# The bias of the values, carried through the output product in two cross attentions

**Profiler page.** How to read it: one execution, slowest core, us unless ns; L and a number is a source line. 1 busy time by engine, 2 the same in 40 slices (tenths; PEclk the granted TensorE clock), 3 DMA queues, 4 the chain that set the end, 5 groups by cost and what they waited for, 6 DMA issues and landing times.

```text
span 3882.6 us, 68005 instructions
## 1 busy us (share of the span) xinstructions
PE 3061.0 (79%) x27044; PEld 2415.5 (62%) x27044; DVE 2048.8 (53%) x4881; ACT 1337.2 (34%) x3077; POOL 645.0 (17%) x512
## 2 busy tenths in 40 slices
PE   6997475787999997498788786834873769999996
PEld 3665464565887876355566664634862548787884
DVE  4566402555666666723467664552434655555554
ACT  1111032223444444411344442203431225555452
POOL 2332102001222323000000000022003002222232
PEclk9998698888999999798789897956985979999998
DMA  3000274002000000000100000023311010000000
GB/s 85 1 1 30 91 251 145 13 2 67 14 10 9 14 10 24 24 15 0 29 17 13 17 6 11 2 74 97 102 52 44 2 56 9 13 9 13 9 5 26
DMA packets 94151, 136.95 MB, mean 35 GB/s; under 512 B 14898, under 2 KB 72186, under 8 KB 93712
## 3 DMA queue, kind: packets, MB, share of 16 engines
q1 hardware_dynamic: 87696, 124.65, 10.2%
q0 software_dynamic: 6144, 7.96, 0.8%
HBM read 116.44 MB, written 18.02 MB: 35 GB/s over the span
## 4 chain that ended last, share of the span: by engine, by line
PE 57%; issue 16%; DVE 13%; POOL 5%; ACT 5%; DMA 3%; POOLq 1%; SPq 1%; ACTq 0%; DVEq 0%
PE bank L380 38%; PE bank L1553 4%; PE scores L1527 3%; PE scores L1150 3%; PE bank L1539 2%; PE bank L1948 2%; DVE neg_max L1203 1%; PE scores L1139 1%; PE bank L1179 1%; DVE o L614 1%; POOL rstd L244 1%; POOL L_expert_in L897 1%; POOL gathered L913 1%; POOL o L649 1%; PE scores L1916 1%
## 5 line engine op out<-in xcount | busy, mean ns | idle before, releaser
L1801 POOL TENSOR_TENSOR probs<-probs,softmax_small 100x722 f32<-100x722 f32 x256 | 353.0, 1399 | 892.7 <-DVE softmax_small L1737 892.7
L380 PE MATMUL bank<-Wv_hi,context_hi_lo 128*128 128x512 f32 (+3 forms) x960 | 321.7, 383 | 45.8 <-DVE context_hi_lo L1673 35.5
L380 PE MATMUL bank<-context_hi_lo,Wk_hi 128*128 128x362 f32 x1152 | 316.9, 356 | 3.7 <-DVE probsT L2097 3.7
L244 POOL TENSOR_TENSOR rstd<-rstd,minus_half 100x4 f32<-100x4 f32 x56 | 56.8, 1014 | 1368.3 <-DVE rstd L231 1368.0
L380 PEld LDWEIGHTS bank<-context_hi_lo,Wk_hi 128*128 128x128 f32 x1152 | 200.7, 189 | 44.4 <-DVE probsT L2097 4.7
L380 PEld LDWEIGHTS bank<-Wv_hi,context_hi_lo 128*128 128x128 f32 (+1 forms) x960 | 174.4, 186 | 83.2 <-issue 52.6
L1539 PE MATMUL bank<-ident,probs 100*128 100x100 f32 (+1 forms) x1536 | 174.8, 257 | 27.9 <-DVE kT L1696 14.3
L308 PE MATMUL bank<-ident,xn 100*128 100x100 f32 x384 | 58.1, 313 | 170.0 <-ACT xn L251 98.2
L1539 PEld LDWEIGHTS bank<-ident,probs 100*128 100x128 f32 (+1 forms) x1536 | 157.9, 151 | 54.8 <-DVE kT L1696 19.2
L380 PE MATMUL bank<-context_hi_lo,Wk_lo 128*128 128x362 f32 x576 | 189.3, 329 | 0.0
L1642 ACT ACTIVATE probs<-probs,softmax_small 100x361 f32<-100x361 f32 x256 | 150.0, 589 | 101.7 <-DVE softmax_small L1726 101.7
(11 more groups left out here) (391 smaller groups left out, 7231.5 us busy)
## 6 DMA issues: line engine op xcount, KB each, us to landing
w<-in_L_ffn_W SPq DMA_DIRECT2D x32, 1024.0 KB, 6.3
contextT<-in_ctxT SPq DMA_DIRECT2D x64, 361.0 KB, 3.0
w<-in_L_ffn_moe_w SPq DMA_DIRECT2D x16, 1024.0 KB, 9.4
L_expert_in<-zero SPq DMA_DIRECT2D x8, 500.0 KB
expert_in<-L_expert_in SPq DMA_DIRECT2D x8, 500.0 KB
L_expert_out<-expert_out SPq DMA_DIRECT2D x8, 500.0 KB
L_xattn_Wq<-in_L_xattn_Wq SPq DMA_DIRECT2D x2, 1024.0 KB
L_xattn_Wo<-in_L_xattn_Wo SPq DMA_DIRECT2D x2, 1024.0 KB
```

The source lines that it names most:

```text
L244: pool.tensor_tensor(rstd, rstd, k.minus_half[0:T, 0:GB], ALU.pow).then_inc(self.s["rstd_done"], 1)
L380: ins = pe.matmul(out, lhsT, rhs, start=(i == 0), stop=(i == len(pairs) - 1))
L1801: pool.tensor_tensor(p, p, inv.unsqueeze(2).broadcast_to([T, 2, S2]), ALU.mult).then_inc(normalised.tick(), 1)
```

**Timings so far.**

| what | value |
|---|---|
| time, median of 3 runs | 3880.21 us (3871.34 to 3884.03) |
| profiled execution, its own time | 3883.89 us |
| profiled execution, span | 3882.6 us |
| mean granted TensorE clock | 0.887 of full speed |
| busy: TensorE matmul | 3061.0 us (79%) |
| busy: VectorE | 2048.8 us (53%) |
| busy: ScalarE | 1337.2 us (34%) |
| the values tile of the layer 1 cross-attention | written from 909.7 to 1499.1 us |
| the values tile of the layer 2 cross-attention | written from 1903.7 to 2294.4 us |

**Task.**

```python
q, k, v = norm(x) @ Wq + bq, ctx @ Wk + bk, ctx @ Wv + bv
p = softmax(q @ k.T * scale)          # for every one of the 16 heads; each row of p sums to 1
x = x + (p @ v) @ Wo + bo
```

**Change tried.** The bias of the values no longer takes part in making the values. It is loaded as columns (128 partitions, one column for each 128 features) instead of as a row copied to 128 partitions. At the start of each of the two stages TensorE multiplies it, broadcast to 100 tokens, by the output weight, into one PSUM bank, and VectorE adds that bank to the output bias. The values are then copied from PSUM to SBUF by ScalarE, in the place in ScalarE's order where `ahead` calls `values`; VectorE no longer has a step for them.

```diff
 # wide_attention
-            bv, bv_loaded = s.row(tag + "_bv", P)
+            bv, bv_loaded = s.plain(tag + "_bv_columns")
...
             k.cur.tensor_rest(one)
+            if biased:
+                pe.wait_ge(*bv_loaded.at(1))
+                pe.wait_ge(*wo_loaded.at(1))
+                bank = one.claim(pe, "out_bias")
+                gemm(pe, bank.t[0:T, 0:D], [(bv[:, c:c + 1].broadcast_to([P, T]), wo[:, c, :]) for c in range(FC)]
+                     ).then_inc(bank.full, 1)
             pe.wait_ge(*wq_loaded.at(1))
...
 # wide_attention, scalar(): the copy that was there for the stage without biases serves both
             def values(b, kc, lo, i):
-                if biased:
-                    return
                 k0, kn = KEY_CHUNKS[kc]
                 act.wait_ge(*one.full(("v", b, i)))
...
 # wide_attention, vector()
-            def values(b, kc, lo, i):
-                if not biased:
-                    return
...
-                dve.tensor_tensor(v[b % 2][0:kn, kc, lo:lo + BANK], one.tile(("v", b, i))[0:kn, :],
-                                  bv[0:kn, lo:lo + BANK], ALU.add).then_inc(one.free(("v", b, i)), 1)
...
             k.cur.vector_rest()
+            if biased:
+                dve.wait_ge(*bo_loaded.at(1))
+                dve.wait_ge(*one.full("out_bias"))
+                dve.tensor_tensor(bo[0:T, :], bo[0:T, :], one.tile("out_bias")[0:T, 0:D], ALU.add
+                                  ).then_inc(one.free("out_bias"), 1)
+                dve.wait_ge(*one.emptied("out_bias"))
...
-                    ahead(n + i, queries, keys, values, context)
+                    ahead(n + i, queries, keys, lambda b, kc, lo, i: None, context)
 # narrow_attention: the same load, product and addition at the start, and in scalar()
+            def values(b, kc):
+                kn, key = KEY_CHUNKS[kc][1], ("v", b, kc)
+                act.wait_ge(*one.full(key))
+                if kc == 0 and b >= 2:
+                    act.wait_ge(*one.full(("heads", DC * (b - 2) + DC - 1)))
+                if kc == 0 and b == 0:
+                    act.wait_ge(*v_zeroed.at(2))
+                act.activation(v[b % 2][0:kn, kc].rearrange("p a (s d) -> p a s d", d=HD)[:, :, 0::3, :],
+                               one.tile(key)[0:kn, 0:D].rearrange("p (a e d) -> p a e d", e=2, d=HD), ACT.Copy
+                               ).then_inc(one.free(key), 1)
...
-                    ahead(n + i, queries, keys, lambda b, kc: None, context)
+                    ahead(n + i, queries, keys, values, context)
 # narrow_attention, vector()
-            def values(b, kc):
...
-                dve.tensor_tensor(v[b % 2][0:kn, kc].rearrange("p a (s d) -> p a s d", d=HD)[:, :, 0::3, :],
-                                  by_head(one.tile(key)[0:kn, 0:D]), by_head(bv[0:kn, :]), ALU.add
-                                  ).then_inc(one.free(key), 1)
...
-                    ahead(n + i, queries, keys, values, context)
+                    ahead(n + i, queries, keys, lambda b, kc: None, context)
```

More of the change, by code:

```diff
@@ L1756, in out @@
                 if biased:
-                    if b == 0:
-                        dve.wait_ge(*bo_loaded.at(1))
                     dve.tensor_tensor(k.x[0:T, b, :], k.x[0:T, b, :], bo[0:T, :], ALU.add).then_inc(bo_added.tick(), 1)
@@ L1955, in out @@
                 pe.wait_ge(*one.emptied(("heads", DC * b + DC - 1)))
-                if b == 0:
-                    pe.wait_ge(*wo_loaded.at(1))
                 gemm(pe, bank.t[0:T, 0:D], [(oT[b % 2][:, c, :], wo[:, c, :]) for c in range(DC)]).then_inc(bank.full, 1)
             k.cur.tensor_rest(one)
+            pe.wait_ge(*bv_loaded.at(1))
+            pe.wait_ge(*wo_loaded.at(1))
+            bank = one.claim(pe, "out_bias")
+            gemm(pe, bank.t[0:T, 0:D], [(bv[:, c:c + 1].broadcast_to([P, T]), wo[:, c, :]) for c in range(DC)]
+                 ).then_inc(bank.full, 1)
             pe.wait_ge(*wq_loaded.at(1))
@@ L3323, in lay_out @@
     for tag in ("L1_xattn", "L2_xattn"):
-        for n in ("bv", "bo"):
-            o[f"{tag}_{n}"] = a[f"{tag}_{n}"][None]
+        o[f"{tag}_bo"], o[f"{tag}_bv_columns"] = a[f"{tag}_bo"][None], columns(a[f"{tag}_bv"])
     o["L2_xattn_Wv"], o["L2_xattn_Wo"] = a["L2_xattn_Wv"].T, a["L2_xattn_Wo"].T
```

**Estimate beforehand.** The prediction took TensorE to bound the wide stage and no single engine the narrow one. Wide stage 0, smaller bias load -2 and narrow stage +6 gave +4 us: 3884 us, 3872 to 3897 in 8 cases of 10.

**After the run.** About level: a run takes 0.28% more time than it did.

The changed kernel took 3889.30 us (median of 15 runs, 3879.89 to 3901.78) against 3879.06 us for the kernel before (median of 15 runs, 3868.90 to 3889.87). The ratio is 1.0028 with a 95% interval of 1.0018 to 1.0038: slower by about 10 us, outside the measurement's uncertainty and just inside 0.3%.

A forecast was written before the change was run, and what follows sets the result against it.

The forecast's parts named there:

- within 0.3%: Whole kernel: the time stays within 0.3% of the kernel before; chance 0.63.
- the wide stage: Wide stage: TensorE sets the pace, so 96 copies moved to ScalarE change nothing; 0, within 4 us either way.
- the rival that the forecast named for a slower kernel: Narrow stage: all 48 copies lengthen ScalarE's chain, 18 us, giving 3896 us; slower by over 0.3% had chance 0.20.
- The smaller load of the bias: Start of the wide stage: the load shrinks from 0.52 MB to 4 KB, 3 us partly overlapped; 2 us off.
- The product of the bias: Start of the wide stage: 8 matmuls run while TensorE waits for weights; their addition costs VectorE under half a microsecond.
- The narrow stage: Narrow stage: the third copy between exponentials delays the keys, making each of 15 batches 0.38 us longer; +6 us.
- The first two copies: Narrow stage: in each batch they follow the head product, where TensorE is busy; 0.
- VectorE's relief: Narrow stage: VectorE loses 48 additions, 20 us; the replaced third one stood where VectorE waited anyway; if on the path, 3860 us.

**Why the prediction was right, and wrong about where the time arises.**

The forecast was 3884 us, 4 us slower, within a range of 3872 to 3897 us, with "within 0.3%" as the likeliest outcome. Measured were 3889.30 us against 3879.06 (ratio 1.0028, 1.0018 to 1.0038). The sign and the range held, but the sum of +4 us was made of terms that did not: the wide stage, put at 0 within 4 us, cost about 9. That the total still fell into the range owes something to luck, since the range was 25 us wide and the errors of the terms went both ways; "within 0.3%" held by 0.0002.

**The wide stage (the cross-attention of layer 1), forecast at 0, cost about 9 us. This is the main cause.** The step was: TensorE sets the pace, ScalarE stays below 60% busy, so the copies "fall behind products that TensorE still has to make". The busy shares were right (319 of 580 us on ScalarE), and they did not decide; nor did the rival that the forecast named for a slower kernel, 18 us from the narrow stage's copies. What decided was what stands behind the copy in ScalarE's order. Once a batch, ScalarE's next job after the fourth piece of the values is the high part of a later batch's context; VectorE needs it for the low part, and shortly behind that in VectorE's order stand the transposed probabilities that TensorE needs at once. Before, ScalarE did the split while TensorE was still making the values. With the copy ahead of it, the split began after the values, and TensorE's head product waited 11.5 us in 14 turns instead of 1.4 us in one. With the split put ahead of the copy and nothing else altered, these waits fell to 1.4 us, TensorE's idle time in the stage from 29.3 to 19.2 us (18.7 before), and the stage from 661.6 to 654.4 us; with the copies back on VectorE it took 651.8 us, and 652.4 before the change. The Trainium skill, in "PSUM — Partial Sum Buffer", section "Engine vs sequencer instructions", says that the queues of ScalarE, VectorE and GpSimd are strict FIFO. The trace agrees: the split, which needs nothing from the values, started at 1223.46 us, in the tail of the copy that started at 1222.96.

**The smaller load of the bias, forecast at -2 us, saved nothing.** The forecast divided the 0.52 MB no longer loaded by the average rate of the stage's first stretch and took most of the 3 us off. Before, the DMA of the weights of the values was issued at 889.92 us and ScalarE began on them at 901.53, 11.6 us later; in the changed kernel at 891.20 and 903.00, 11.8 us later, and 11.1 to 12.1 us in the six other runs with the small load. From the start of the stage to its first scores it was 42.2 us before and 42.3 in the changed kernel (41.4 to 42.2 in the others). So the weights came no earlier for the smaller load, by more than some tenths of a microsecond. The product of the bias was rightly called free: TensorE made it (16 matmuls in the trace, where the forecast counted 8) within its wait for the weights and the context, from 896.47 us on for 5.35 us; its remaining wait there was 6.4 us instead of 18.8. The addition took VectorE 0.41 us once a stage. With this part of the change alone, all values copied by VectorE, the ratio to before was 0.9997 (0.9983 to 1.0011).

**The narrow stage (the cross-attention of layer 2), forecast at +6 us: the mechanism is there, its price is not settled.** The third copy of each batch does stand between two exponentials, and the keys come 0.27 us later each time (3.78 instead of 3.51 or 3.52 us after the turn's scores), not the full 0.38 us of the copy. Fifteen times 0.27 is 4 us. TensorE's idle time in the stage grew by as much, to 83 us from 79 to 80 us, and went back with the third copy alone returned to VectorE. The first two copies, forecast at 0, added nothing to it. Whether the kernel pays these 4 us is open: at the same time at the lower clock the stage took 439.4 us before and 439.4 us with all copies on ScalarE, while over all traces it took 442.5 us on average with all copies on ScalarE, 438.7 with the third on VectorE and 436.9 with none on ScalarE.

**VectorE's relief was rightly valued at nothing.** It lost 79 us of work, and no stage got shorter for it. In the wide stage TensorE's weight loads had waited for VectorE's additions for 1.4 us in all. In the narrow one it waited 11.7 us for them and 8.5 us for ScalarE's copies in their place, which the later keys outweighed (49.2 us of waits instead of 43.8).

**What the sum looks like now.** The wide stage is at 661.1 us on average of the three traces with that arrangement, 8.6 us above before; the narrow stage adds somewhere between nothing and 6 us. The stretch between the two stages, whose code was not touched, took 352.0 us in the one trace of before and 349.2 to 350.0 us in the seven others. TensorE was busy there for 261.85 us at a mean clock of 0.82 before, and for 258.7 to 260.6 us at 0.83 in the others, so these 2 us look like the clock of one execution and not like a gain of the change. The 10 us measured are thus mainly the wide stage's 9; how the small rest divides is not known.

**What to carry to other kernels.**

Before moving a copy out of PSUM to a less busy engine, look at what stands next in that engine's order and who waits for it. Here a copy that had to wait for TensorE held up the work behind it, on an engine that was busy for 55% of the time. Putting the work that needed nothing from TensorE ahead of that copy gave back 7 of the 9 us that the wide stage had lost. And before reading a difference of a few microseconds out of two profiles, compare how long each spent at the lower clock.

**What the runs showed of the hardware that was not expected.**

A plain copy of 128x512 from PSUM took VectorE 692 ns, the same as the addition of a bias on the way; ScalarE needs 597 ns for the same copy. At 128x256 it was 415 ns against 385.

The narrow stage has no fixed length. The same arrangement of its instructions took 446.2, 439.4 and 441.9 us in three executions, and spent 109.2, 88.8 and 95.6 us of it at the lower clock. Three stretches of the changed kernel (us, busy and count of PE, PEld, DVE, ACT, POOL, then granted clock) show how a piece at the lower clock begins:

```profile
1955.00:1958.00 3.00, 1.57 (x19) 0.99 (x18) 1.64 (x3) 2.49 (x6) 0.00 (x0) 1.00 0.00 0
1958.00:1961.00 3.00, 2.10 (x56) 2.10 (x56) 2.46 (x4) 1.31 (x3) 0.00 (x0) 0.50 0.46 129
1961.00:1964.00 3.00, 3.00 (x58) 2.71 (x51) 0.78 (x1) 0.60 (x2) 0.00 (x0) 0.50 0.01 3
```

TensorE is busy for 1.57 of 3 us, and the granted clock then falls from 1.00 to 0.50, that is from 2.4 to 1.2 GHz. It stays there over both following stretches, 6 us, though TensorE is busy throughout the last one. In the corresponding stretch before, with TensorE busy for 1.41 of 3 us, the clock stayed at 1.00 over the next 6 us. The Trainium skill, in "TensorE: Matmul & The Clock Gate", section "What's actually happening", says that the throttled state is the default and activity releases it. The rows agree in that the fall follows a stretch with idle time; but the pair shows that as much idle time need not bring it down, and a single trace of such a stage can mislead by 7 us.
